# Attention with routed experts on one core: the q and k projections two heads earlier in a step, and the indirect writes of GpSimd dealt out anew

**Profile.** The page is one execution under the profiler, slowest core; times in us unless marked ns, Lnnn a source line. Parts: engine busy times, 40 slices in busy tenths (PEclk is TensorE's granted clock), DMA queues, the critical chain, the costliest instruction groups (busy, mean ns, idle before and its releaser), DMA issues. The chain is left out here.

```text
span 1384.8 us, 26101 instructions
## 1 busy us (share of the span) xinstructions
PE 957.3 (69%) x7421; PEld 871.8 (63%) x7421; DVE 891.3 (64%) x2243; ACT 565.0 (41%) x1184; POOL 779.4 (56%) x1067
## 2 busy tenths in 40 slices
PE   3257887778778777776850018789999999856753
PEld 2246776667657766665740017788898999856753
DVE  7044576557666656665751216897877878649998
ACT  0224543444344434433410114666656666522220
POOL 6322235566565656666477104888888888822332
PEclk9779998998898889998965558999999999967786
DMA  3233334445554444445222695455655665357774
GB/s 104 76 101 107 114 121 149 152 148 155 162 151 145 148 154 154 146 154 162 95 98 103 242 299 172 141 156 176 180 172 173 176 183 173 92 204 270 257 269 150
DMA packets 134442, 220.97 MB, mean 160 GB/s; under 512 B 17859, under 2 KB 107181, under 8 KB 130224
## 3 DMA queue, kind: packets, MB, share of 16 engines
q1 hardware_dynamic: 108560, 164.23, 39.9%
q0 software_dynamic: 21408, 51.18, 9.9%
q10 hardware_dynamic: 4352, 4.20, 0.9%
HBM read 130.07 MB, written 97.57 MB: 164 GB/s over the span
## 5 line engine op out<-in xcount | busy, mean ns | idle before, releaser
L1397 PE MATMUL ps_gu<-x_hi,gu_s 128*96 128x256 f32 x1272 | 287.8, 311 | 57.7 <-DVE act L1378 49.1
L1164 POOL DMA_INDIRECT yk_scratch<-y_sb,ids x254 | 274.0, 1079 | 73.4 <-issue 56.0
L641 DVE TENSOR_REDUCE mx<-ps 128x2 f32<-128x512 f32 x256 | 175.4, 687 | 165.4 <-PE ps L868 163.8
L502 ACT ACTIVATE pt<-ps 128x512 f32<-128x512 f32 x256 | 155.3, 617 | 292.4 <-PE ps L882 290.6
L1397 PEld LDWEIGHTS ps_gu<-x_hi,gu_s 128*96 128x96 f32 x1272 | 205.4, 180 | 60.3 <-issue 45.8
L346 POOL DMA_INDIRECT xs_scratch<-rows,slot_u x192 | 191.2, 996 | 72.7 <-issue 70.6
L868 PE MATMUL ps<-k_st,q_st 128*128 128x256 f32 x512 | 127.3, 334 | 147.5 <-issue 77.3
L868 PEld LDWEIGHTS ps<-k_st,q_st 128*128 128x128 f32 x512 | 86.6, 211 | 171.0 <-issue 125.0
L1397 PE MATMUL ps_gu<-x_lo,gu_s 128*96 128x256 f32 x636 | 191.5, 301 | 0.0
L880 PE MATMUL ps<-q_st,k_st 128*128 128x256 f32 x512 | 145.9, 305 | 2.3 <-issue 1.2
L882 PE MATMUL ps<-nmx,sel 128*128 128x256 f32 x512 | 140.2, 295 | 0.0
(11 more groups left out here) (199 smaller groups left out, 2206.0 us busy)
## 6 DMA issues: line engine op xcount, KB each, us to landing
xin<-xs_scratch SPq DMA_DIRECT2D x127, 264.0 KB
wres<-yk_scratch SPq DMA_DIRECT2D x16, 1536.0 KB, 6.9
q_st<-qk_scratch SPq DMA_DIRECT2D x64, 256.0 KB
k_st<-qk_scratch SPq DMA_DIRECT2D x64, 256.0 KB
xs_scratch<-padt SPq DMA_DIRECT2D x33, 264.0 KB, 2.7
qk_scratch<-qk_hi SPq DMA_DIRECT2D x64, 128.0 KB
qk_scratch<-qk_lo SPq DMA_DIRECT2D x64, 128.0 KB
wres<-in_wall SPq DMA_DIRECT2D x1, 5120.0 KB, 27.4
```

Of the source, the lines that this page charges most:

```text
L502: a.activation(pt[:, h % 8], ps2[h % 2][:], ACT.Exp).then_inc(s["probs"], 1)
L641: v.tensor_reduce(mx[:, :, h], ps1[h % 2][:], axis=AX.X, op=ALU.max).then_inc(s["max_done"], 1)
L1164: g.indirect_dma_start(out=yk_dram, out_offset=bass.IndirectOffsetOnAxis(ap=ids[:, c % IB, i:i + 1], axis=0), in_=y_sb[:, c % YB, i], in_o ...
L1397: ins = t.matmul(out, a, b, start=start and i == 0, stop=stop and i == len(terms) - 1)
```

**Starting point.**

- time, median of 3 (lowest, highest): 1380.16 us (1379.38, 1384.74)
- the profiled execution: its own time: 1386.52 us
- the profiled execution: its span: 1384.8 us
- TensorE busy (matmul): 957.3 us, 69%
- VectorE busy: 891.3 us, 64%
- ScalarE busy: 565.0 us, 41%
- GpSimd busy: 779.4 us, 56%
- granted TensorE clock, mean: 0.857 of full speed

**Reference program.**

```python
B, S, D, H = 16, 256, 256, 16            # as drawn for x
h = _layernorm(x) * (1 + ca) + sa
q = (h @ Wq.T + bq) * cos(rot)           # per head: 16 columns
k = (h @ Wk.T + bk) * sin(rot)
v =  h @ Wv.T + bv
attn = softmax(q @ k.T / sqrt(dh) * spiral)
x = x + ga * ((attn @ v) @ Wo.T + bo)
h = _layernorm(x) * (1 + cb) + sb
w, i = top_k(sigmoid(h @ gate_w), 6)     # 32 experts, weights normalised
x = x + gb * (routed(h, w, i) + shared(h))
```

**Modification.** TensorE projects q and k at heads 0 and 1 of a step in place of 1 and 2. ScalarE copies them out at heads 0 and 1 in place of 2 and 3, still ahead of the `exp` of the head, and its `o_hi` copy at head 1 goes behind the `exp` of that head. GpSimd's 12 indirect writes of a batch stood as 4 ahead of `qk_lo`, 2 after the row copies, and 6 ahead of `h1_lo`; now none is ahead of `q`'s low part, 1 is between the low parts of q and k, 4 follow, 2 come after the row copies, 2 ahead of `h1_lo` and 3 behind it. The three waits of `scatter` stand at its first call only.

```diff
             def scatter(n, tiles):
-                wait_apart(pool, s["slots_ready"], n.done(), s["pool_apart"])
-                wait_apart(pool, s["rows_copied"], n.done(TT), s["pool_apart"])
-                wait_apart(pool, s["ids_put"], n.done(), s["pool_apart"])
+                if tiles[0] == (0, 0):
+                    wait_apart(pool, s["slots_ready"], n.done(), s["pool_apart"])
+                    wait_apart(pool, s["rows_copied"], n.done(TT), s["pool_apart"])
+                    wait_apart(pool, s["ids_put"], n.done(), s["pool_apart"])
...
             def step(n0, n1, n2, n3, n4, n5, n6, m):       # GpSimd
-                if n6:
-                    scatter(n6, [(0, k) for k in range(4)])
-                if n1:
-
-                    for i, name in enumerate(("q_evac", "k_evac")):
+                places = [(j, k) for j in range(TT) for k in range(TOPK)]
+                for i, name in enumerate(("q_evac", "k_evac")):
+                    if n1:
                         pool.wait_ge(s[name], n1.done())
                         ge(pool, s["qk"[i] + "_stored"], n1.n * 64)
                         g.tensor_tensor(qk_lo[:, i], qk[:, i], qk_hi[:, i].bitcast(F32), ALU.subtract)\
                             .then_inc(s["qk_split"], 1)
+                    if n6:
+                        scatter(n6, places[0:1] if i == 0 else places[1:5])
...
                 if n6:
-                    scatter(n6, [(0, k) for k in range(4, TOPK)])
+                    scatter(n6, places[5:7])
                 if n0 or n4:
                     newton(m)
...
                 if n6:
-                    scatter(n6, [(1, k) for k in range(TOPK)])
+                    scatter(n6, places[7:9])
                 if n0:
                     pool.wait_ge(s["h1_ready"], n0.done())
                     ge(pool, s["v_ready"], n0.n)
                     g.tensor_tensor(h1_lo[:], h1[:], h1_hi[:].bitcast(F32), ALU.subtract)\
                         .then_inc(s["h1_lo_ready"], 1)
+                if n6:
+                    scatter(n6, places[9:12])
...
-                    if n4 and i == 1:                      # ScalarE, ahead of the exp of the head
-                        ...
-                        a.activation(o_hi[:], ps_m[2][:], ACT.Copy).then_inc(s["o_hi_ready"], 1)
...
-                    if n1 and i in (2, 3):
-                        j = i - 2
+                    if n1 and i in (0, 1):
+                        j = i
                         act.wait_ge(s["qk"[j] + "_ready"], n1.done())
...
                     if i < LAG and n3:
                         exp(n3, i + H - LAG)
                     if i >= LAG and n2:
                         exp(n2, i - LAG)
+                    if n4 and i == 1:
+                        ...
+                        a.activation(o_hi[:], ps_m[2][:], ACT.Copy).then_inc(s["o_hi_ready"], 1)
...
+                    if n1 and i == 0:                      # TensorE
+                        project(n1, 0, "q", 0)
                     if n1 and i == 1:
-                        project(n1, 0, "q", 0)
-                    if n1 and i == 2:
                         project(n1, 1, "k", 1)
```

More of the change, by code:

```diff
@@ L461, in step @@
                             .then_inc(s["h1_ready"], 1)
-                    if n4 and i == 1:
-                        act.wait_ge(s["oF_ready"], n4.done())
-                        ge(act, s["att_ready"], n4.n)
-                        a.activation(o_hi[:], ps_m[2][:], ACT.Copy).then_inc(s["o_hi_ready"], 1)
                     if n4 and i == 4:
@@ L495, in step @@
                         exp(n2, i - LAG)
+                    if n4 and i == 1:
+                        act.wait_ge(s["oF_ready"], n4.done())
+                        ge(act, s["att_ready"], n4.n)
+                        a.activation(o_hi[:], ps_m[2][:], ACT.Copy).then_inc(s["o_hi_ready"], 1)
             def exp(n, h):
```

**Outcome.** New time over old: 0.9965, so close to no change.

| | before | after |
|---|---|---|
| time, median | 1382.48 us (20 runs, 1379.12 to 1384.85) | 1377.34 us (20 runs, 1372.24 to 1381.82) |
| ratio, 95% interval | | 0.9965 (0.9954 to 0.9975) |
| the profiled execution: time, span | 1386.52 us, 1384.8 us | 1376.96 us, 1375.0 us |
| a step of attention, from the rows | 40.06 us | 39.62 us |

The account below looks back on a forecast made before the run. The prediction took a loop through HBM (storing k, loading k_st) to bound each 40 us attention step. Some 15 steps times 2.7 us saved gave 40 us, hence 1340 us, range 1320 to 1370.

Parts of the forecast that it names:

- a loop through HBM: Attention step of about 40 us: first scores wait for k_st, after 5 us of idle TensorE.
- would be done about 10 us after the step's first scores: GpSimd's low part of k: done after about 10 us instead of 12.7, one indirect write fitting between the low parts.
- So 2.5 to 3 us leave the loop: Attention step: the earlier low part of k shortens the loop through HBM by 2.5 to 3 us.
- More with the stores; I count nothing for that: DMA traffic in a step: fewer indirect writes compete with the loads, more with the stores; counted as nothing.
- Landing takes the other 17 us: Loop through HBM: loads issued 23 us after the step's first scores; their landing takes the other 17 us.
- the next limit: h1_lo, ending only 0.8 us ahead of the first scores, would limit next, but four of six writes ahead go elsewhere.
- The way to the other side: Attention step: later o_hi and five writes delay other work, losing 3.5 us per step; about 1392 us; slower chance 0.08.

**Why the prediction was wrong.**

The main cause, outright: the first scores of a step wait for a load of k_st that runs on two of the 16 DMA engines (busy share 0.13 where it runs alone), and the stores that the change brings forward queue behind the rest of the last batch's k_st on those two engines. So the change brought k's low part forward by 3.2 us in the step and the load of k_st by 0.3 us, and the kernel gained 0.35%. With all loads of k_st cut into transfers of 16 rows, so that they use all engines, the kernel before took 1275.36 us in place of 1381.57 us, ratio 0.9202 (0.9163 to 0.9242).

- The prediction had a loop through HBM (store k, load it back as k_st) set the step of 40 us. That was right. TensorE stood idle 4.7 us ahead of the first scores after the change as it did 5.1 us before, and taking away the slow leg of the loop took 106 us off the kernel.
- That k's low part, which GpSimd makes and SyncE then stores, would be done about 10 us after the step's first scores in place of 12.7 was right: it was 9.5 us.
- "So 2.5 to 3 us leave the loop" is the step that failed. It took the stretch from the low part of k to the loads as a fixed length that moves along with its start. It isn't: the first store was issued 3.6 us earlier in the step, a pair of stores was then held 4.23 us at its issue, and the load of k_st was issued 22.8 us after the first scores in place of 23.1. The end of that stretch hangs on the two DMA engines, which carried the second half of the last k_st until 12.9 us after the first scores (14.0 before). From there it took the stores about as long as they take on a free queue: 8.7 us before and 9.6 us after, on average over ten steps, until the last one had landed, and 8.6 us from their first issue where the second half of k_st ran on all engines. With the new heads alone and GpSimd's writes in their old places the kernel took 1382.74 us against 1382.63: nothing. With the second half of k_st on all engines the load of q_st did follow the stores forward, 13.2 us after the first scores in place of 15.9, and the change was then worth 22.7 us (1374.31 against 1396.98 us).
- "More with the stores; I count nothing for that", of the indirect writes that now compete with the stores, put a term at nothing that has a size once the stores are free to start. With the second half of k_st on all engines, the stores of a step took 11.2 us with the change and 8.6 us without it, and of the 3.0 us at k's low part 1.0 us was left at the load of k_st. The indirect writes beside the stores are the difference that the trace shows there (155 pieces of them in that time in place of 8); no run isolated it.
- "Landing takes the other 17 us" was read rightly, but taken as given. These 17 us were the largest term of the loop and the one that the change leaves alone: two transfers of 256 KB on two engines. With all loads of k_st cut, the idle time ahead of the first scores was gone.
- The forecast named h1_lo, which the projection of q waits for, as the next limit, made harmless by moving four writes away from ahead of it. So it was: it ends 5.8 us ahead of the first scores in place of 0.8. The new places of the writes by themselves gave 1378.97 us against 1382.63, ratio 0.9971 (0.9955 to 0.9987), so most of the small gain is theirs; through which wait is open.
- The way to the other side that the prediction named, a later o_hi and what waits behind it, did appear: ScalarE's o_hi copy came 2.4 us later in the step (3 to 4 were forecast), and between 200 and 660 us TensorE waits 23.4 us in 12 steps for o_lo, which is made from it, a wait that was not among the long ones before. It isn't what took the forecast gain: the microseconds were still there at k's low part and were lost behind it, in the transfers, which o_hi doesn't feed; and with the second half of k_st on all engines the change was worth 22.7 us with o_hi still behind the copies of k.

The Trainium skill bears on the failed step. "DMA: Bandwidth & Descriptors", section "Queues, rings and completion order", says that each DMA engine takes its descriptors in ring order. The trace agrees: the stores of q, issued 3.6 us earlier in the step, landed no earlier while the k_st pieces were ahead of them (the load that waits for them was issued 20.1 us after the first scores in place of 19.8).

**What to carry to other kernels.**

When a loop goes through HBM, read how full the DMA engines are while it waits: a long transfer at a busy share near 2/16 (here 0.13, at 53 GB/s) points to one that was not spread, and here work made ready earlier only stood in the queue behind it. Look at the first axis of each transfer; here a broadcast axis of length 2 cost 106 us, and cutting it into transfers of 16 rows was worth some 20 times the reordering. Before counting a saved microsecond, follow it to the next event that something else also sets.

**What the runs showed of the hardware.**

- A transfer of 32 rows of 8 KB written as a broadcast axis of 2 over 16 rows kept two DMA engines' worth of the 16 busy (share 0.13), at 0.31 us a piece. Written as two transfers of 16 rows it no longer did: exactly two such pieces were in flight during 2.3 of 200 us in place of 94. SyncE took 1.71 us to issue four such transfers where two of the other kind took 1.32 us.
- A store can be held at its issue: a pair that takes 1.3 us to issue took 4.2 and 4.6 us in the steps shown while older pieces were still waiting on two engines. In the second of them, with the new heads alone, the mean busy share of the 16 engines was 0.12 and 0.33 meanwhile (462 to 464 and 464 to 466 us).
- The stores are not spread over all engines either. While little else than their pieces of 1 KB was in flight (427 to 431 us of the kernel before), the mean busy share was 0.45 to 0.54, that of some eight engines, and eight pieces at a time were the most frequent number; the first axis of each store in HBM is 8 heads. No run widened them.
- Spreading half of the slow loads made the kernel slower by 1.0% (ratio 1.0061 to 1.0145): from the load of the half that stayed on two engines to the first scores it then took 20.9 us in place of 17.0. Spreading all made it faster by 8%.
